# Fourth unit of a node step turned in two banks and copied by two engines, with new orders at the transition to the nodes

**Trace summary.** How to read it: one execution, slowest core, us unless ns; L and a number is a source line. 1 busy time by engine, 2 the same in 40 slices (tenths; PEclk the granted TensorE clock), 3 DMA queues, 4 the chain that set the end, 5 groups by cost and what they waited for, 6 DMA issues and landing times.

```text
span 248.1 us, 5978 instructions; the slowest of 8 cores (244.7 to 248.1 us)
## 1 busy us (share of the span) xinstructions
PE 233.8 (94%) x1973; PEld 186.3 (75%) x1973; DVE 202.6 (82%) x510; ACT 172.5 (70%) x491; POOL 123.3 (50%) x241
## 2 busy tenths in 40 slices
PE   8979999999999999999999898899999999999992
PEld 8745667676777777999997677787877778776771
DVE  5399879978786747997768896789898989989893
ACT  2354976787573516778956875758898989898870
POOL 5059994454020475999013100486258484848410
PEclk9999999999999999999999999979999999999998
DMA  5999303073039630000000000000000000000000
GB/s 113 236 252 240 112 1 108 0 269 115 0 116 303 189 126 1 0 3 0 3 1 0 3 3 1 3 0 0 3 4 3 3 0 3 0 3 1 4 3 21
DMA packets 4157, 13.92 MB, mean 56 GB/s; under 512 B 640, under 2 KB 1568, under 8 KB 3744
## 3 DMA queue, kind: packets, MB, share of 16 engines
q1 hardware_dynamic: 4128, 13.54, 19.0%
HBM read 13.41 MB, written 0.13 MB: 55 GB/s over the span
## 4 chain that ended last, share of the span: by engine, by line
PE 56%; DVE 17%; POOL 8%; issue 8%; ACT 5%; DMA 3%; SPq 1%; POOLq 0%; DVEq 0%; ACTq 0%
PE ps L1127 6%; PE ps L988 6%; POOL kpad L631 6%; PE ps L857 4%; PE ps L840 4%; PE ps L968 4%; PE ps L1160 4%; PE ps L829 4%; PE ps L1109 3%; DMA w_kvc<-in_kc 3%; DVE r_nm L1959 3%; POOL kpad L642 2%; PE ps L1106 2%; DVE nm L1745 2%; ACT pq L1522 2%
## 5 line engine op out<-in xcount | busy, mean ns | idle before, releaser
L1522 ACT ACTIVATE pq<-ps,r_nm 128x256 f32<-128x256 f32 (+1 forms) x112 | 55.7, 507 | 5.8 <-DVE r_nm L1959 5.5
L1959 DVE TENSOR_REDUCE r_nm<-ps 128x2 f32<-128x512 f32 (+1 forms) x64 | 43.3, 681 | 3.0 <-PE ps L1106 2.1
L1127 PE MATMUL ps<-cst,pq 128*128 128x128 f32 x256 | 41.4, 280 | 1.5 <-ACT pq L1522 1.3
L1127 PEld LDWEIGHTS ps<-cst,pq 128*128 128x128 f32 x256 | 29.9, 143 | 9.7 <-ACT pq L1522 5.6
L1401 ACT ACTIVATE pq<-ps,nm 128x508 f32<-128x508 f32 x32 | 22.0, 688 | 20.2 <-DVE nm L1745 19.8
L642 POOL TENSOR_SCALAR kpad<-parts 64x128 fp32r<-64x128 f32 x56 | 16.6, 296 | 28.9 <-DVE parts L1951 25.1
L1527 ACT COPY w<-ps 128x512 f32<-128x512 f32 x32 | 18.8, 588 | 8.5 <-PE ps L1127 8.0
L1522 ACT ACTIVATION_READ_ACCUMULATOR pq<-ps,r_nm 128x1 f32 x112 | 23.0, 205 | 0.0
L1965 DVE COPY w<-ps 128x512 f32<-128x512 f32 x32 | 21.8, 683 | 1.2 <-PE ps L1127 1.1
L1109 PE MATMUL ps<-kpad,parts 128*128 128x512 f32 x64 | 21.5, 437 | 0.8 <-DVE kpad L2080 0.5
L1745 DVE TENSOR_REDUCE nm<-ps 128x1 f32<-128x508 f32 x32 | 21.6, 675 | 0.0
(11 more groups left out here) (278 smaller groups left out, 581.8 us busy)
## 6 DMA issues: line engine op xcount, KB each, us to landing
raw<-in_raw SPq DMA_DIRECT2D x6, 640.0 KB, 4.3
w<-in_w2T SPq DMA_DIRECT2D x2, 1024.0 KB, 6.6
w<-in_w1T SPq DMA_DIRECT2D x1, 2048.0 KB, 11.6
probs<-in_up SPq DMA_DIRECT2D x2, 512.0 KB, 10.8
w_qo<-in_w_qo SPq DMA_DIRECT2D x1, 512.0 KB, 14.0
w_kvc<-in_kc SPq DMA_DIRECT2D x1, 384.0 KB, 7.2
w_kvc<-in_w_kv SPq DMA_DIRECT2D x1, 384.0 KB, 10.5
w<-in_w_ipa SPq DMA_DIRECT2D x1, 384.0 KB, 15.4
```

What stands on the lines that cost most here:

```text
L1127: last = pe.transpose(ps[:, 2 + u % 2, 128 * n:128 * n + 128], pq[:, at % 4, 128 * n:128 * n + 128], ident)
L1522: a.activation(pq[:, place % 4, nk * n:nk * n + nk], ps[:, score_bank(i, u), nk * n:nk * n + nk], ACT.Exp, bias=r_nm[:, t, h:h + 1], accum ...
L1959: v.tensor_reduce(r_nm[:, t, 4 * g + at[0]:4 * g + at[-1] + 1], ps[:, score_bank(i, u), :].rearrange("p (n k) -> p n k", n=len(at)), AX.X, ...
```

**Timings so far.**

| | before |
|---|---|
| median of 3 runs | 247.83 us (247.76 to 248.37) |
| profiled execution, its own time | 249.99 us |
| span of the slowest core, core 1 | 248.1 us |
| spans of the 8 cores | 244.7 to 248.1 us |
| TensorE busy, weight loads | 233.8 us (94%), 186.3 us (75%) |
| VectorE busy | 202.6 us (82%) |
| ScalarE busy | 172.5 us (70%) |
| GpSimd busy | 123.3 us (50%) |

**Computes.**

```python
x = x + tanh(g_xattn[0]) * L0_xattn(layernorm(x), ctx_768)   # 16 heads of 64
x = x + tanh(g_ffn[0]) * L0_ffn(layernorm(x))                # 8 experts, top 2
x = x + tanh(g_xattn[1]) * L1_xattn(layernorm(x), ctx_768)   # 8 heads of 16, 512 keys
x = x + tanh(g_ffn[1]) * L1_ffn(layernorm(x))                # the six nodes

def L1_ffn(inputs):                                          # 8 heads of 16, 256 keys
    nodes = {-1: inputs}
    lind = 0
    for c in range(6):
        nsrc = min(c + 1, 5)
        snode = c - nsrc
        q = ew[c, 0] * (nodes[c - 1] @ We[lind + nsrc - 1] + be[...])
        k = ew[c, 1] * (nodes[snode] @ We[lind] + be[...])
        v = ew[c, 2] * (nodes[snode + nsrc // 2] @ We[lind + nsrc // 2] + be[...])
        nodes[c] = act_w[c] * mha(q, k, v, Wq[c], Wk[c], Wv[c], Wo[c]) + q
        lind += nsrc
    return layernorm(nodes[5])
```

**Change tried.** In each node step the fourth unit's turn is split: its first half goes to bank 3 and is copied by VectorE, its second half to bank 2 and is copied by ScalarE. Two semaphores are new, `half_turned` and `half_copied`; the second half of the values waits for the latter. TensorE's and VectorE's orders in the node steps change: `node_keys` stands first in its step, `output` behind the first half turn of unit 0, `node_values` before the last half turn, the key's low part behind the third row maximum. At the transition each tile's second group of first keys has a bank of its own (bank 1 + t) and does not wait for the other tile's; VectorE makes tile 0's low parts around the normalization of tile 1 and ahead of `q_stack(2)`; GpSimd copies tile 0's padded blocks before `pair_queries(TT)` and tile 1's by pairs behind it; tile 1's transpose goes to bank 2; the first half of the values of step 1 is given in two pieces; seven rounds of `keep_busy` take the place of twelve. The diff, cut to its core:

```diff
+            k1_pad = [0]
+
+            def first_pads(t, part, heads):
+
+                cols = slice(128 * t, 128 * t + 128)
+                pool.wait_ge(Z["k1_lo" if part else "k1_hi"], t + 1)
+                for n in heads:
+                    rows = slice(32 * (n % 4), 32 * (n % 4) + 32)
+                    g.tensor_scalar(kpad[lo_rows(n) if part else rows, 0, 0, n, cols], k_first[rows, part, cols].bitcast(F32), 1.0, 0.0,
+                                    ALU.mult, ALU.add).then_inc(Z["k1_pads"], 1)
+                    k1_pad[0] += 1
+                    pool.wait_ge(Z["k1_pads"], k1_pad[0])
+
+            for part in range(2):
+                first_pads(0, part, range(4, 8))
             pair_queries(TT)
-            for part, done in ((0, "k1_hi"), (1, "k1_lo")):
-                pool.wait_ge(Z[done], TT)
-                for n in range(H1 // 2, H1):
-                    rows = slice(32 * (n % 4), 32 * (n % 4) + 32)
-                    g.tensor_scalar(kpad[lo_rows(n) if part else rows, 0, 0, n, :], k_first[rows, part, :].bitcast(F32), 1.0, 0.0,
-                                    ALU.mult, ALU.add).then_inc(Z["k1_pads"], 1)
-                    if part or n == H1 - 1:
-                        pool.wait_ge(Z["k1_pads"], H1 // 2 * part + n - H1 // 2 + 1)
+            for pair in (4, 6):
+                for part in range(2):
+                    first_pads(1, part, (pair, pair + 1))
...
+            def third_turn(i, half):
+
+                at = before(i) + 3
+                pe.wait_ge(Z["r_exp_done"], exps(at, half))
+                pe.wait_ge(*copied(i, 3 - half, -2 * (1 - half)))
+                for n in range(2 * half, 2 * half + 2):
+                    last = pe.transpose(ps[:, 3 - half, 128 * n:128 * n + 128], pq[:, at % 4, 128 * n:128 * n + 128], ident)
+                last.then_inc(Z["r_turned" if half else "half_turned"], 1)
...
+                if half == 1 and r:
+                    pe.wait_ge(Z["half_copied"], i - TT + 1)
+                for k in keys or range(kt):
...
-                        pe.wait_ge(Z["k1_lo"], t)
-                    elif g:
                         pe.wait_ge(*copied(TT - 1, UNITS[0] - 2))
-                    mm(ps[:, 2 if g else 4 + t, 128 * t:128 * t + 128], f_k[:, 0, 128 * g:128 * g + 128], nodes[:, 0, 128 * t:128 * t + 128],
+                    mm(ps[:, 1 + t if g else 4 + t, 128 * t:128 * t + 128], f_k[:, 0, 128 * g:128 * g + 128], nodes[:, 0, 128 * t:128 * t + 128],
                        start=True, stop=True).then_inc(Z["k1_full" if g else "k0_full"], 1)
...
-            keep_busy(0, 5)
+            keep_busy(0, 3)
             x3_T(1)
-            keep_busy(0, 3)
+            keep_busy(0, 2)
             first_keys(1)
             second_keys(1)
-            keep_busy(0, 4)
+            keep_busy(0, 2)
...
                 if t == 0:
+                    if 1 < r < NODES:
+                        node_keys(r)
                     if i > TT:
                         turn(i - 1, 2, 0)
                         turn(i - 1, 2, 1)
-                    if 1 < r < NODES:
-                        node_keys(r)
                     r_scores(i, 0)
                     if i > TT:
-                        turn(i - 1, 3, 0)
-                        turn(i - 1, 3, 1)
+                        third_turn(i - 1, 0)
                     r_scores(i, 1)
                     if i > TT:
+                        third_turn(i - 1, 1)
                         inverses(i - 1)
                         r_values(i - 1, 0)
+                        r_values(i - 1, 1)
                     if i == TT:
                         out_bias_products()
                         keep_busy(2, 2)
+                    r_scores(i, 2)
+                    turn(i, 0, 0)
                     if i > TT:
+                        output(i - 1)
+                    turn(i, 0, 1)
+                    turn(i, 1, 0)
+                    r_scores(i, 3)
+                    if i + 1 < STEPS:
+                        queries(i + 1)
+                    node_values(r - 1)
+                    turn(i, 1, 1)
+                else:
+                    if i > TT:
+                        turn(i - 1, 2, 0)
+                        turn(i - 1, 2, 1)
+                    r_scores(i, 0)
+                    r_scores(i, 1)
+                    if i > TT:
+                        third_turn(i - 1, 0)
+                        third_turn(i - 1, 1)
+                        r_values(i - 1, 0)
+                        inverses(i - 1)
                         r_values(i - 1, 1)
                     r_scores(i, 2)
                     turn(i, 0, 0)
                     if i + 1 < STEPS:
                         queries(i + 1)
                     turn(i, 1, 1)
-                    node_values(r - 1)
-                else:
-                    if i > TT:
-                        turn(i - 1, 2, 0)
-                        turn(i - 1, 2, 1)
-                    r_scores(i, 0)
-                    r_scores(i, 1)
-                    if i > TT:
-                        turn(i - 1, 3, 0)
-                        turn(i - 1, 3, 1)
-                        inverses(i - 1)
-                        r_values(i - 1, 0)
-                        r_values(i - 1, 1)
-                    r_scores(i, 2)
-                    if i > TT:
-                        output(i - 1)
-                    turn(i, 0, 0)
-                    turn(i, 0, 1)
-                    turn(i, 1, 0)
-                    r_scores(i, 3)
-                    if i + 1 < STEPS:
-                        queries(i + 1)
-                    turn(i, 1, 1)
             node_edges(STEPS - 1)
             turn(STEPS - 1, 2)
+            third_turn(STEPS - 1, 0)
             r_values(STEPS - 1, 0)
-            turn(STEPS - 1, 3)
+            third_turn(STEPS - 1, 1)
             inverses(STEPS - 1)
             r_values(STEPS - 1, 1)
             output(STEPS - 1)
...
+            def third_copy(i):
+                act.wait_ge(Z["r_turned"], before(i) + 4)
+                a.copy(r_probs[:, i % TT, 512 * 3 + 256:512 * 4], ps[:, 2, 256:512]).then_inc(Z["copied_odd"], 1)
...
+            def third_copy(i):
+                dve.wait_ge(Z["half_turned"], i - TT + 1)
+                v.tensor_copy(r_probs[:, i % TT, 512 * 3:512 * 3 + 256], ps[:, 3, 0:256]).then_inc(Z["half_copied"], 1)
...
-            x3_stats(1)
-            x3_norm(1)
-            q_stack(2)
-
-            for t in range(TT):
-                for n in range(H1 // 2):
-                    if n == 2:
-                        dve.wait_ge(Z["k1_hi"], t + 1)
-                        v.scalar_tensor_tensor(k_first[:, 1, 128 * t:128 * t + 128], ps[:, 2, 128 * t:128 * t + 128], f_b[:, 2, 0, 1:2],
-                                               k_first[:, 0, 128 * t:128 * t + 128].bitcast(F32), ALU.add, ALU.subtract).then_inc(Z["k1_lo"], 1)
...
+            x3_stats(1)
+            first_lo(0, (0, 1))
+            x3_norm(1)
+            v.tensor_copy(xs[:, 1, :], x3_rows(1))
+            first_lo(0, (2, 3))
+            second_lo(0)
+            q_stack(2)
+            first_lo(1, (0, 1))
+            second_lo(1)
+            first_lo(1, (2, 3))
...
             for i in range(TT, STEPS):
                 r, t = divmod(i, TT)
                 if t == 0:
-                    if i == LAST_ROWS_AT:
-                        v.tensor_tensor(x2[:, :, :], xs[:, :, :], gb[:, 1, :].unsqueeze(1).broadcast_to((128, TT, D)), ALU.add)
                     if i > TT:
                         copy_even(i - 1, 2)
                         widen(i - 1)
                     r_row_max(i, 0)
+                    if i > TT:
+                        third_copy(i - 1)
+                    r_row_max(i, 1)
+                    if i > TT:
+                        inverse(i - 1)
+                    if i == LAST_ROWS_AT:
+                        v.tensor_tensor(x2[:, :, :], xs[:, :, :], gb[:, 1, :].unsqueeze(1).broadcast_to((128, TT, D)), ALU.add)
+                    if i > TT:
+                        normalize(i - 1)
                     if i == TT:
                         key_lo(1)
-                    if i > TT:
-                        inverse(i - 1)
-                    r_row_max(i, 1)
-                    if i == TT:
                         out_biases()
-                    if i > TT:
-                        normalize(i - 1)
                     r_row_max(i, 2)
                     copy_even(i, 0)
                     r_row_max(i, 3)
                     value_strips(r - 1)
                 else:
                     if i > TT:
-                        widen(i - 1)
+                        copy_even(i - 1, 2)
                     r_row_max(i, 0)
                     if i > TT:
-                        copy_even(i - 1, 2)
-                        inverse(i - 1)
+                        widen(i - 1)
+                        third_copy(i - 1)
                     r_row_max(i, 1)
                     if i > TT:
```

(64 more changed lines are left out.)

**Forecast.** No engine was taken to have much room around the change, TensorE being busy 13.55 of 14.00 us. 247.8 - 1.4 - 0.2 - 0.1 = 246.1, given as 246.4 us for a possible give-back; range 244.2 to 249.2.

**Effect.** About level: a run takes 0.47% more time than it did.

The changed kernel takes 249.31 us (median of 20 runs, 248.01 to 249.87) where the kernel before takes 247.82 us (247.46 to 249.21): a ratio of 1.0047, 95% interval 1.0036 to 1.0059. It is slower by 1.5 us between the medians and by 1.2 us by the ratio, and the interval leaves 1 out. The profiled execution took 249.16 us.

A forecast was written before the change was run, and what follows sets the result against it.

The forecast's parts named there:

- The transition, 1.4 us gained: Before the first node scores: tile 0's low parts move into VectorE's wait for tile 1's rows; at most 1.8 us, counted 1.4.
- tile 1's high parts by 158.8 us: At the transition: ScalarE's high parts of tile 1 end at 158.8, one reason to count 1.4 us instead of 1.8.
- GpSimd's pads: Padding for the second pair: some of the transition's 1.4 us may be given back there, so 246.4 instead of 246.1 us.
- The node steps, 0.2 us gained: Over six pairs of node steps: VectorE's added copies and ScalarE's relief nearly cancel, about 0.2 us gained.
- VectorE's 0.41 us copy: Node steps: a 256-column copy added to VectorE twelve times, estimated about 0.41 us each, 4.9 us of load.
- a shorter wait of ScalarE: Node steps: ScalarE's 0.59 us copy is halved, giving it about 0.25 us back ahead of its first exponentials.
- free time of VectorE: Node steps: VectorE is free about 1.1 us in a pair of about 13.3 us; the copies take 0.8 of it.
- The key's low part off ScalarE's way: Node steps: the low part no longer stands before the row maximum for which ScalarE waited 0.43 us.
- The last step, 0.1 us gained: At the end of the kernel: the last step ends about 0.1 us earlier.
- The strongest way to the other side: Node steps: every score bank waits for VectorE, six pairs grow by 0.5 us each, giving 249.4 us; slower had chance 0.25.

**Why the prediction was wrong.**

The change made the kernel slower, 249.31 against 247.82 us, or 0.47% by the ratio of all runs, where 246.4 us was forecast. Measured step by step, each kernel against the one before on its own chip: the new transition alone 0.9955; with the new node steps as well 1.0005; with the filler cut as well 1.0047. In microseconds of 247.8 that is 1.1 gained, 1.2 lost and 1.0 lost. Two steps of the prediction failed: it put the cut of the filler at nothing without a reason, and it let gains and losses in the node steps cancel, where they cost 1.2 us.

- **The transition, 1.4 us gained: right.** The sum took tile 0's low parts off VectorE's chain ahead of the first node scores. In the traces that stretch fell from 12.39 to 11.03 us, and the new transition with the old node steps took 246.66 us against 247.93. One reading behind it was off: ScalarE was said to have made tile 1's high parts by 158.8 us, but that was only the first two of four. The last two ended at 160.78 us, as their product on TensorE waited 1.09 us for a low part of tile 0 by VectorE. The change took that wait away too, so the 1.4 us came out all the same, in part by luck. The fear that GpSimd's pads would give some of it back didn't come true.
- **The filler: missing from the sum.** The change cut the matmuls that keep TensorE busy at the transition from twelve rounds to seven. The prediction didn't price that at all. With the twelve rounds back the changed kernel took 248.11 us, and no core in 12 executions had a mean granted clock of 0.985 or less; with seven, 15 of 20 had one. In a kernel with the new transition and the old node steps, going from twelve rounds to seven moved the time from 246.66 to 248.47 us. That was on another chip, but there, too, two kernels with the new transition and twelve rounds had no core under 0.992 in 11 executions. TensorE was busy 5.6 of the 5.6 us ahead of the first node scores with twelve rounds and 4.9 of 5.6 with seven; two microseconds later the clock of some cores went to 1.2 GHz of 2.4, and stayed there for about 7 us while TensorE was the engine that all waited for. The slowest of eight cores sets the time, so a fall on any one core counts: in one execution of one program three of eight cores fell to 0.984 or 0.985 and five stayed at 0.994 or more. In the kernel before the same cut makes no long fall and costs 0.3 us (248.24 us), so the price belongs to the filler and the new transition together. The Trainium skill, page "TensorE: Matmul & The Clock Gate", section "What's actually happening", says that "the default state is throttled, and activity releases the throttle". This case agrees: taking filler away lowered the clock. The same section of the Trainium skill says that the window in which activity is watched is free-running and isn't reset by a kernel's start. No run here shows this; that some cores fell and others didn't in one execution would fit it.
- **The node steps, 0.2 us gained: wrong in sign.** With twelve rounds in both, the new node steps cost 1.45 us between the medians (248.11 against 246.66) and 1.2 us by the ratios. A pair of steps grew by 0.13 to 0.36 us (in the middle 13.39 against 13.24), and from the first node scores to the third unit's of the last step it is 76.84 against 75.68 us on core 2. The prediction weighed VectorE's 0.41 us copy (its size was right) against a shorter wait of ScalarE and free time of VectorE, 0.8 of 1.1 us in a pair, and took the orders for small improvements of their own. It counted VectorE's free time over a pair, where an odd step has hardly any. There the next step's scores now hang on VectorE alone, from the third row maximum over the key's low part (0.87 us), a copy and the last maximum to the query stack, 3.8 us from the third unit's scores to the next step's; with the old node steps the low part is made ahead of that maximum, and it is 3.55 us. The orders are the price of the halves. The second half goes to the bank that unit 2 still holds, so it waits for VectorE: with the halves alone, in the old orders, the kernel took 252.38 us, with six waits of about 1 us. The new orders put that copy first and take the wait away, but cost by themselves: 248.95 us with the fourth unit whole, against 246.66. Together they stand at 248.11. Between the changed kernel and the one before, a middle even step gets shorter (6.39 to 6.15 us) and the odd one longer by more (6.88 to 7.25).
- **The key's low part off ScalarE's way: right about the wait, not about the gain.** Putting it back ahead of the third row maximum raised ScalarE's waits for maxima from 3.2 to 5.1 us and the time from 248.11 to 249.02 us. But the old node steps have 3.6 us of these waits and still take 246.66 us, and ScalarE's waits for the turned fourth and second units rose from 5.1 to 9.1 us with the new ones. So this part of the new order is needed once VectorE has its extra copy.
- **The last step, 0.1 us gained: not found.** From the scores of the last step's third unit to the end it is 10.3 us with the old and the new node steps.
- **The strongest way to the other side** (each pair 0.5 us longer by VectorE's load, 249.4 us) gave nearly the measured time (249.31 us) by luck. It had VectorE's part right in kind, but the pairs grew by 0.13 to 0.36 us and not by 0.5, and the clock, which it left out, did the rest.

The main cause of the slower time is thus double: new node steps that take back what the transition gained, shown by 248.11 against 246.66 us, and a filler cut that at the new transition costs 1.0 to 1.8 us by the clock, shown by 249.31 against 248.11 and by 248.47 against 246.66. With either one left out the kernel can't be told from the one before: 1.0005 (0.9987 to 1.0023) with twelve rounds, 1.0010 (0.9989 to 1.0032) with seven rounds and the old node steps.

Open: why the same cut costs the kernel before only 0.3 us (248.24 us, with clocks no lower than 0.988). Its first node scores come 1.4 us later, but no run separated that from the rest of its order, and with twelve rounds TensorE is busy 5.51 of the 6.60 us ahead of them, no more than in the kernel whose clock fell (4.90 of 5.60). Which of the new orders costs the 2.3 us without the halves wasn't tried; the key's low part was moved back only with the halves in place.

**What to carry to other kernels.**

Filler matmuls in a stretch where TensorE waits can be worth their place: before cutting them, look at the granted clock of every core behind that stretch, over many executions, as the slowest core pays. When a stretch is made shorter, keep the filler and see whether it delays anything; here twelve rounds and seven gave the same 11.03 us. And a buffer split over two banks ties its reader to both banks' releases: name the copy that frees the second one, and where it stands in its engine's order, before counting the shorter copies as a gain. Free time of an engine in a pair of steps is worth something only where its work isn't what the next step waits for.

**What the runs showed of the hardware that was not expected.**

- The clock fell about two microseconds behind a stretch in which TensorE was busy 4.9 of 5.6 us and had no idle time over 0.6 us. The falls behind the transition came in two lengths, about 3 and about 7 us. The short ones are there with twelve rounds too, in the kernel before and in the changed one; all long ones came with seven rounds and the new transition. Over the span the short ones left a mean clock of 0.987 to 0.993 and the long ones 0.982 to 0.985. A short one cost core 7 of the changed kernel with twelve rounds 0.7 us (88.61 us from the last attention scores to the scores of the last step's third unit, 87.88 on its core 2), a long one 2.6 us in the kernel with the new transition and the old node steps (90.51 us to the last unit's scores on core 2 with seven rounds, 87.94 with twelve).
- Copies out of PSUM by VectorE took 0.28, 0.41 and 0.68 us for 128, 256 and 512 columns, by ScalarE 0.27, 0.37 and 0.59 us: halving one saves 0.22 to 0.27 us and not half.
